# The opening of the second attention: another order of the same work on TensorE, ScalarE and VectorE

## The diff under test

TensorE makes the latent queries of pairs 4 and 5, then the key and value latents of the second token tile, then the latent queries of pairs 6 and 7; the fused product of pair 6 goes behind the scores of pairs 0 and 1. ScalarE writes the high part of the second tile's latents ahead of the second group of queries, and copies the fused product of pair 6 after the first exponential. VectorE takes the minima of pairs 0 and 1 ahead of the low parts of the second group of queries; `latent(1)` stays behind these and now also follows the first `l1_share`.

```diff
--- before.py
+++ after.py
@@ -621,21 +621,24 @@
         latents(0)
 
         e.wait_ge(*at("cqA"))
-        for g in range(2):
+
+        def latent_queries(g, js):
             e.wait_ge(*(at("x3", 1) if g else at("fm", 7)))
-            for j in range(4 * g, 4 * g + 4):
+            for j in js:
                 for k in range(2):
                     p = x.matmul(bank[6 + g][:, j % 4 * 128:j % 4 * 128 + 128], MT[0:QROWS[k], k, j * 128:j * 128 + 128], CQ[0:QROWS[k], k, :],
                                  start=k == 0, stop=k == 1)
-            p.then_inc(*mark("latq", g))
-            if g == 0:
-                for k in range(2):
-                    p = x.matmul(bank[2][:, 256:272], CQ[0:QROWS[k], k, :], RT[0:QROWS[k], k, :], start=k == 0, stop=k == 1)
-                p.then_inc(*mark("rr"))
-                turn(3, 1)
+            if js[-1] == 4 * g + 3:
+                p.then_inc(*mark("latq", g))
+
+        latent_queries(0, range(0, 4))
+        for k in range(2):
+            p = x.matmul(bank[2][:, 256:272], CQ[0:QROWS[k], k, :], RT[0:QROWS[k], k, :], start=k == 0, stop=k == 1)
+        p.then_inc(*mark("rr"))
+        turn(3, 1)
+        latent_queries(1, range(4, 6))
         latents(1)
-        fuse_vo(6)
-
+        latent_queries(1, range(6, 8))
 
         def l1_score(j):
             e.wait_ge(*at("cdl", 1))
@@ -701,6 +704,7 @@
 
         l1_score(0)
         l1_score(1)
+        fuse_vo(6)
         fuse_vo(7)
         l1_rest()
         for j in range(8):
@@ -958,10 +962,9 @@
         queries(0, 0)
         queries(0, 1)
         turn_copy(3, 1)
+        latent(1)
         queries(1, 0)
-        latent(1)
         queries(1, 1)
-        fused(6)
 
         def l1_exp(j):
 
@@ -986,6 +989,7 @@
             x.copy(RB[j % 2][:, :], bank[l1_score_bank[j % 3]][:, 0:128]).then_inc(*mark("rb", j))
 
         l1_exp(0)
+        fused(6)
         for j in range(8):
             if j + 1 < 8:
                 l1_exp(j + 1)
@@ -1316,8 +1320,6 @@
         queries_low(0, 0)
         queries_low(0, 1)
         latent_low(1)
-        queries_low(1, 0)
-        queries_low(1, 1)
 
         def l1_least(j):
 
@@ -1343,8 +1345,10 @@
 
         l1_least(0)
         l1_least(1)
+        queries_low(1, 0)
+        l1_share(0)
+        queries_low(1, 1)
         latent(1)
-        l1_share(0)
         for j in range(8):
             if j >= 1:
                 l1_weighed(j - 1)
```

## What the kernel has to compute

```python
# x: (256 tokens, 256); h = layernorm(x); 16 heads of 128
c_kv = h @ W_DKV.T + b_DKV                  # 64 latents for keys and values
c_q  = h @ W_DQ.T + b_DQ                    # 192 latents for queries
k = c_kv @ W_UK.T + b_UK                    # per head
v = c_kv @ W_UV.T + b_UV
q = c_q @ W_UQ.T + b_UQ
probs = softmax(q @ k.T / sqrt(128))
x = x + concat(probs @ v) @ W_O.T + b_O
```

## The kernel as it stood

| What | Value |
|---|---|
| time, median of 3 runs | 158.04 us (157.09 to 158.41) |
| profiled execution, its own time | 157.79 us |
| its span, first to last instruction of the slowest core | 156.0 us |
| TensorE (PE) busy | 143.9 us, 92% |
| VectorE (DVE) busy | 81.6 us, 52% |
| ScalarE (ACT) busy | 68.4 us, 44% |
| GpSimd (POOL) busy | 70.8 us, 45% |
| chain that ended last | PE 76%, DVE 9%, ACT 5%, DMA 5% |

### Its profile

How to read it: one execution, slowest core, us unless ns; L and a number is a source line. 1 busy time by engine, 2 the same in 40 slices (tenths; PEclk the granted TensorE clock), 3 DMA queues, 4 the chain that set the end, 5 groups by cost and what they waited for, 6 DMA issues and landing times.

```text
span 156.0 us, 3075 instructions; the slowest of 8 cores (154.1 to 156.0 us)
## 1 busy us (share of the span) xinstructions
PE 143.9 (92%) x1165; PEld 120.1 (77%) x1165; DVE 81.6 (52%) x241; ACT 68.4 (44%) x211; POOL 70.8 (45%) x98
## 2 busy tenths in 40 slices
PE   7469996999999999999999898899988999999992
PEld 7335665667889998999988895677757799999971
DVE  1634899636734162625166549555715679842211
ACT  3214663699872131311125554677650642233330
POOL 1801899699950040301011309999501069997000
PEclk9956999999999999999999999999999999999999
DMA  5999999999957960000029992800000000000000
GB/s 79 231 296 290 337 323 355 333 311 340 328 209 258 286 275 0 0 4 0 0 71 316 271 362 95 303 4 2 0 0 0 4 0 0 0 4 0 0 0 34
DMA packets 4622, 22.31 MB, mean 143 GB/s; under 512 B 640, under 2 KB 1152, under 8 KB 2944
## 3 DMA queue, kind: packets, MB, share of 16 engines
q1 hardware_dynamic: 4608, 22.13, 44.3%
HBM read 21.99 MB, written 0.13 MB: 142 GB/s over the span
## 4 chain that ended last, share of the span: by engine, by line
PE 76%; DVE 9%; ACT 5%; DMA 5%; issue 2%; SPq 1%; POOL 0%; ACTq 0%
PE ps L743 10%; PE ps L528 7%; PE ps L763 7%; PE ps L370 5%; PE ps L465 5%; DMA w_qkv<-in_w 5%; PE ps L473 4%; PE ps L537 3%; PE ps L685 3%; PE ps L691 3%; PE ps L415 3%; PE ps L664 3%; PE ps L650 3%; PE ps L628 2%; PE ps L424 2%
## 5 line engine op out<-in xcount | busy, mean ns | idle before, releaser
L1411 POOL TENSOR_TENSOR rs<-ve,negh 128x1 f32<-128x1 f32 x11 | 6.6, 607 | 48.6 <-DVE ve L1041 27.0
L1005 ACT ACTIVATE SG<-ps 128x176 f32<-128x176 f32 x18 | 5.7, 317 | 16.1 <-PE ps L743 16.0
L763 PE MATMUL ps<-fuse_place,QT 128*128 128x256 f32 (+1 forms) x50 | 12.2, 381 | 0.1
L1459 POOL TENSOR_TENSOR bacc<-bacc,btmp 128x256 f32<-128x256 f32 x15 | 11.3, 753 | 1.3
L1398 DVE SCALAR_TENSOR_TENSOR rope_place<-SG,cw,ps 128x176 f32<-128x176 f32 x16 | 6.1, 393 | 10.8 <-ACT SG L1005 10.8
L528 PEld LDWEIGHTS ps<-HT,mlp_place 128*128 128x128 f32 x96 | 11.0, 192 | 0.1
L528 PE MATMUL ps<-HT,mlp_place 128*128 128x128 f32 x96 | 11.0, 275 | 0.0
L370 PE MATMUL ps<-w_qkv,HT 128*128 128x512 f32 (+1 forms) x16 | 8.5, 706 | 2.3 <-DMA w_qkv<-in_w 2.3
L972 ACT ACTIVATE P<-ps,l1m 128x256 f32<-128x256 f32 x16 | 7.4, 469 | 6.7 <-DVE l1m L1330 6.6
L763 PEld LDWEIGHTS ps<-fuse_place,QT 128*128 128x128 f32 (+1 forms) x50 | 9.0, 190 | 1.4 <-ACT QT L1020 0.5
L854 ACT ACTIVATE P<-ps,mx 128x128 f32<-128x128 f32 x32 | 9.5, 437 | 1.0 <-DVE mx L1169 1.0
(11 more groups left out here) (264 smaller groups left out, 390.3 us busy)
## 6 DMA issues: line engine op xcount, KB each, us to landing
fuse_place<-in_w SPq DMA_DIRECT2D x4, 1158.0 KB, 16.0
mlp_place<-in_w SPq DMA_DIRECT2D x4, 1056.0 KB, 13.3
mlp_place<-in_w SPq DMA_DIRECT2D x3, 768.0 KB, 27.8
mlp_place<-in_w SPq DMA_DIRECT2D x4, 512.0 KB, 22.8
fuse_place<-in_w SPq DMA_DIRECT2D x2, 1024.0 KB, 11.5
fuse_place<-in_w SPq DMA_DIRECT2D x1, 1152.0 KB, 5.5
w_moe<-in_w SPq DMA_DIRECT2D x1, 1056.0 KB, 18.3
fuse_place<-in_w SPq DMA_DIRECT2D x1, 1056.0 KB, 6.6
```

The lines of the kernel that those rows point to most:

```text
L763: p = x.matmul(bank[2][:, 0:256], HMT[g % 2][0:n, i * 128:i * 128 + 128], moe_down(c)[0:n, :], start=c == 0, stop=c == MOE_CHUNKS - 1, ski ...
L1459: x.tensor_tensor(bacc[:, :], bacc[:, :], to[:, :], ALU.add).then_inc(*mark("bt"))
```

## A guess before measuring

From the second attention's first transpose to the end, TensorE was taken to bound the kernel. The value latents would end at 94.6 + 3.98 = 98.6 us, delaying that transpose 0.6 us: 158.04 + 0.6 gives 158.6 us, range 157.8 to 159.3.

## Measured

The edit cost 1.0% of the run time.

| What | Before | After |
|---|---|---|
| time, median of 8 runs each | 158.11 us | 159.4 us |
| ratio to before, 95% interval | 1 | 1.0105 (1.0081 to 1.0129) |
| profiled execution, its own time and span | 157.79 and 156.0 us | 159.3 and 157.5 us |
| TensorE busy | 143.9 us | 145.1 us |
| granted clock, lowest of the eight cores, 97 to 107 us | 1.00 | 0.83 |

The change made the kernel slower by 1.05% (0.81% to 1.29%), about 1.66 us. The medians alone differ by 1.29 us (0.82%), the low end of that interval.

What follows compares the result with a forecast made beforehand.

Steps and rivals of the forecast that it cites:

- The cause in the schedule: First transpose of the second attention: it also waits for the value latents, last in VectorE's queue, so starts 0.6 us later.
- the earlier minimum and exponential: Pairs 0 and 1, second attention: earlier scores bring the first minimum near 94.6 instead of 95.60, the exponential about 1 us earlier.
- 3.98 us from there to the end of the value latents: VectorE, from the first minimum: both low halves (1.41 us) and the first reciprocal (0.16 us) come between, ending at 98.6 us.
- that delay did pass through whole: Behind the first transpose: all work is the same and follows TensorE, so the 0.6 us reaches the end.
- the sum without a term for the clock: Whole kernel: 158.04 + 0.6 gives 158.6 us, with no amount for lost clock.
- a longer pause of TensorE could cost clock: Ahead of the first transpose: would be slower still, no size given; slower by over 1% had chance 0.11.

## Looking back

### Why the prediction gave the right direction and the wrong size

The forecast was 0.6 us on top of 158.04 us, 158.6 us; the change cost 1.29 us by the medians and 1.66 us by the ratio of 1.0105 (1.0081 to 1.0129), and its 159.4 us lie just outside the range of 157.8 to 159.3.

- **The cause in the schedule was right.** The forecast said that the earlier minimum and exponential buy nothing, because the first transpose of the second attention also waits for the value latents, which the change leaves last on VectorE behind both low halves. The trace after names just these latents as what released the transpose, which starts 0.81 us later. Moved ahead of the low halves, that one 0.22 us instruction brought the kernel back to a ratio of 1.0004 (0.9970 to 1.0037).
- **Its size was short by 0.2 us.** Forecast: first minimum 1.0 us earlier, and 3.98 us from there to the end of the value latents in place of 2.41, together 0.6 us. Measured: the minimum 0.94 us earlier (counted from ScalarE's turned copy of the first tile, which no part of the change precedes), and 98.49 - 94.32 = 4.17 us, as the value latents had overlapped the end of the second bias by 0.09 us, which the low half now in their place does not, and as short waits stand between the steps. The transpose came 0.81 us later, and the next layernorm 0.82 us later on every core that kept its clock, so that delay did pass through whole, as forecast.
- **The step that failed is the sum without a term for the clock.** The forecast said that a longer pause of TensorE could cost clock, and left it unpriced. The pause grew from 1.03 to 1.75 us, and behind it the granted clock fell from 1.00 to 0.50 on four of eight cores, 1.19 us on each. The time is that of the slowest core, and in each of the eight runs that was a core with a mean clock of 0.967 or 0.968 over its span, lower than any core in 23 runs before (0.974). With six matmuls of no use put into the pause no core fell, and the ratio was 1.0055 (1.0024 to 1.0086), 0.87 us, which is about the schedule's 0.82 us alone.
- **The new order on TensorE and ScalarE needs the new order on VectorE.** With VectorE's old order and the rest changed, the transpose still started 0.79 us later than before: the second group's high halves end later, so the low halves, the minima and the value latents do (0.65 us), and a copy of the fused product now follows the first exponential and holds the transpose's bank. In the changed kernel these two are not what delays it: with the value latents alone moved forward, the transpose started 0.81 us earlier than before.

The main cause is thus one late start with two prices. The first transpose of the attention starts 0.81 us later because the value latents stand behind both low halves, which costs 0.82 us on all cores; and the pause of 1.75 us that this leaves on TensorE drops the clock on some, 1.19 us on each. Of the latter the time shows 0.8 us by the ratios with and without the pause filled, 0.3 us by the medians; its exact share stays open.

"TensorE: Matmul & The Clock Gate" in the Trainium skill, Part 1, gives the clock two levels, 1.2 and 2.4 GHz, and says of the rise to the upper one that its point differs between runs of one kernel. The traces agree on the levels: the rows show 1.00 at the end of the pause, then 0.50, then 1.00 again. Of the fall they show a spread between cores: one and the same pause drops four and spares four. What decides which cores fall stays open.

### What to carry to other kernels

When a step moves forward on an engine that works in order, list everything that its consumer waits for, and see what else on that engine moved back: a 0.22 us instruction behind 1.4 us of other work undid a gain of 0.94 us. A pause of the matrix engine is not only its length: if it grows, compare the granted clock of every core behind it, as the slowest core gives the time. Counting from an instant that the change can't reach separates the schedule (the same on all cores) from the clock (some cores).

### What the runs showed of the hardware

TensorE's pauses of 1.03 us (before) and 0.41 us (filled) ahead of the first transpose left the clock at 1.00 on all eight cores. Pauses of 1.75 us (the changed kernel) and 1.72 us (VectorE's old order put back) dropped it to 0.50 on four and on two of eight. The fall came after the pause, when TensorE was working again: on core 7 the pause ended at 98.58 us, the clock was 0.76 from 99.5 to 100 us, 0.50 from 100 to 102, and 1.00 again from 103.5.
